# The softmax layer's value products in four pieces of one key tile each

### What does this kernel compute?

```python
q, k, v = (split_heads(h @ w.T) for w in (wq, wk, wv))   # 16 heads of 16
scores = jnp.einsum('bhtc,bhkc->bhtk', q, k) * scale
scores = jnp.where(causal, scores, -jnp.inf)
attn = jax.nn.softmax(scores, axis=-1)
out = jnp.einsum('bhtk,bhkc->bhtc', attn, v)
```

### Which lines change?

In the softmax layer the eight matmuls of a half become two pieces of four, one key tile each, and the places change: key tile 0 at u == 1 and key tile 3 at u == 3 of the group's first pair, key tile 1 at u == 0 and key tile 2 at u == 2 of its second. In the 40 slots these are 1, 3, 5, 7 and so on by tens; they were 2 and 7. Each piece waits for the masks that it needs (4, 4, 5 and 6 of the group's six). In the linear layer the pieces stay where they were, in pairs. The order of the key tiles and the signals at the end are the same.

```diff
+    PIECES = ((0, 1), (0, 3), (1, 0), (1, 2)) if softmax else ((0, 2), (0, 2), (1, 2), (1, 2))
...
-            def values(bg, G, half, par):
-
-                e.wait_ge(s["masked"], 24 * bg + 6 * G + 4 + 2 * half)
-                if half == 0:
+            def values(bg, G, piece, par):
+
+                e.wait_ge(s["masked"], 24 * bg + 6 * G + (4, 4, 5, 6)[piece])
+                if piece == 0:
                     e.wait_ge(s["v_done"], 2 * (bg + 1))
                     since(e, s["pv_copied"], 4 * bg + G)
-                for j in ((0, 3), (1, 2))[half]:
-                    for hd in range(4):
-                        gi, sl = hd // 2, hd % 2
-                        at = [1024 * gi, 1024 * gi + 640, 2048 + 256 * gi, 1024 * gi + 512][j]
-                        mm = e.matmul(pv[32 * hd:32 * hd + 32, P * j:S], vaug[par][:, j, 4 * G + hd, :],
-                                      pT[G % 2][:, sl, at:at + S - P * j], start=(j == 0), stop=(j == 2),
-                                      tile_position=(0, 32 * hd), skip_group_check=True)
-                if half == 1:
+                j = (0, 3, 1, 2)[piece]
+                for hd in range(4):
+                    gi, sl = hd // 2, hd % 2
+                    at = [1024 * gi, 1024 * gi + 640, 2048 + 256 * gi, 1024 * gi + 512][j]
+                    mm = e.matmul(pv[32 * hd:32 * hd + 32, P * j:S], vaug[par][:, j, 4 * G + hd, :],
+                                  pT[G % 2][:, sl, at:at + S - P * j], start=(j == 0), stop=(j == 2),
+                                  tile_position=(0, 32 * hd), skip_group_check=True)
+                if piece == 3:
                     mm.then_inc(s["pv_ready"], 1)
...
-                        if u == 2 and valid(bg, n):
-                            values(bg, G, p % 2, par if p >= 4 else 1 - par)
+                        for piece, where in enumerate(PIECES):
+                            if where == (p % 2, u) and valid(bg, n):
+                                values(bg, G, piece, par if p >= 4 else 1 - par)
```

### What does the profiler show before the change?

The page is one execution under the profiler, slowest core; times in us unless marked ns, Lnnn a source line. Parts: engine busy times, 40 slices in busy tenths (PEclk is TensorE's granted clock), DMA queues, the critical chain, the costliest instruction groups (busy, mean ns, idle before and its releaser), DMA issues. The chain is left out here.

```text
span 2389.1 us, 48528 instructions
## 1 busy us (share of the span) xinstructions
PE 2084.6 (87%) x14362; PEld 1574.5 (66%) x14362; DVE 1612.9 (68%) x4434; ACT 1158.0 (48%) x2161; POOL 624.3 (26%) x970
## 2 busy tenths in 40 slices
PE   3799998999999999597999999389898998989698
PEld 2566666666666666376999999356666666656476
DVE  5677777777777777254666666567777777776466
ACT  1366555556555665244333333255555555554354
POOL 2222222222222222100111111323333333333132
PEclk7799999999999999798999999799999999999678
DMA  2444444444444443395111110265555555554333
GB/s 90 76 84 96 87 86 89 82 82 83 90 98 85 90 82 64 97 197 159 36 42 46 53 35 27 61 124 103 126 110 112 124 116 118 118 106 85 133 106 114
DMA packets 117987, 221.75 MB, mean 93 GB/s; under 512 B 31628, under 2 KB 43364, under 8 KB 117604
## 3 DMA queue, kind: packets, MB, share of 16 engines
q1 hardware_dynamic: 115812, 219.79, 40.8%
q10 hardware_dynamic: 2048, 0.53, 0.1%
HBM read 85.39 MB, written 33.62 MB: 50 GB/s over the span
## 5 line engine op out<-in xcount | busy, mean ns | idle before, releaser
L576 DVE CUSTOM_DVE_ANT_0 soft_nat<-soft_nat,soft_neg_mask 128x512 f32<-128x512 f32 (+3 forms) x1024 | 483.7, 513 | 158.4 <-PE soft_nat L677 140.2
L482 ACT ACTIVATE soft_pT<-soft_st 128x512 f32<-128x512 f32 x640 | 374.6, 599 | 318.0 <-PE soft_st L695 316.3
L458 POOL TENSOR_SCALAR_AFFINE_SELECT soft_pT<-soft_pT 128x256 f32<-128x256 f32 (+1 forms) x384 | 181.0, 497 | 668.0 <-ACT soft_pT L482 643.1
L677 PE MATMUL soft_nat<-soft_pack 96*128 96x512 f32 (+3 forms) x1024 | 300.5, 355 | 61.5 <-DVE soft_mcol L576 56.0
L458 POOL TENSOR_SCALAR_AFFINE_SELECT lin_pT<-lin_pT 128x256 f32<-128x256 f32 (+1 forms) x384 | 188.0, 517 | 428.5 <-ACT lin_pT L484 211.4
L587 DVE COPY lin_pT<-lin_st 128x512 f32<-128x512 f32 x320 | 217.1, 685 | 112.7 <-PE lin_st L695 111.7
L695 PE MATMUL soft_st<-soft_pack 97*128 97x512 f32 (+3 forms) x1024 | 287.2, 342 | 4.8 <-DMA soft_pack<-soft_mrow 3.5
L677 PEld LDWEIGHTS soft_nat<-soft_pack 96*128 96x128 f32 x1024 | 171.8, 192 | 153.5 <-DVE soft_mcol L576 110.7
L484 ACT ACTIVATE lin_pT<-lin_st 128x512 f32<-128x512 f32 x320 | 187.2, 595 | 176.2 <-PE lin_st L695 176.2
L695 PE MATMUL lin_st<-lin_pack 96*128 96x512 f32 (+3 forms) x1024 | 253.9, 349 | 13.7 <-DVE lin_pT L587 13.1
L695 PEld LDWEIGHTS lin_st<-lin_pack 96*128 96x128 f32 x1024 | 157.9, 190 | 63.2 <-issue 33.5
(11 more groups left out here) (222 smaller groups left out, 4339.6 us busy)
## 6 DMA issues: line engine op xcount, KB each, us to landing
soft_pack<-soft_split SPq DMA_DIRECT2D x768, 64.0 KB, 2.4
lin_pack<-lin_split SPq DMA_DIRECT2D x768, 64.0 KB, 2.4
soft_ln_x<-in_x SPq DMA_DIRECT2D x16, 512.0 KB, 3.6
soft_xres<-in_x SPq DMA_DIRECT2D x16, 512.0 KB, 3.5
x_after<-soft_xres SPq DMA_DIRECT2D x16, 512.0 KB, 2.6
comp_raw<-in_b SPq DMA_DIRECT2D x32, 256.0 KB, 4.6
comp_raw<-in_a SPq DMA_DIRECT2D x32, 256.0 KB, 4.4
ffn_x<-x_after SPq DMA_DIRECT2D x16, 512.0 KB, 4.0
```

Source lines behind the costliest of these rows:

```text
L458: e.affine_select(out=part, in_=part, pattern=[[0, part.shape[1]], [1, P]], compare_op=ALU.is_ge, fill=0.0, base=0, channel_multiplier=-1) ...
L482: e.activation(dst, bank[:], ACT.Exp, scale=float(HD) ** -0.5).then_inc(s[f"exp{i}_done"], 1)
L576: mm = e.tensor_tensor_reduce(bank[:, at:at + keys], bank[:, at:at + keys], neg_mask[:, S - keys:S], 1.0, LOWEST, ALU.add, ALU.max, cols[: ...
L677: mm = e.matmul(bank[:, at:at + keys], pack[0:MAX_ROW, 0, hd, P * t:P * t + P], pack[0:MAX_ROW, 1, hd, 0:keys], start=(i == 0), stop=True, ...
```

### How fast was the old version?

| what | value |
|---|---|
| median of 3 runs | 2397.6 us |
| profiled execution, own time | 2390.83 us |
| its span in the profile | 2389.1 us |
| granted TensorE clock, mean | 0.939 |
| TensorE busy, 100 to 880 us (softmax attention) | 720.79 of 780 us |
| VectorE busy, same stretch | 582.08 us |
| ScalarE busy, same stretch | 455.38 us |
| GpSimd busy, same stretch | 205.03 us |

### What did the forecast say?

In the softmax stage TensorE was taken as nearest to a bound, coupled to VectorE by two score banks. Terms of +8, +10 and -11 us summed to +7 us, giving 2405 us, range 2376 to 2430 us.

### What happened to the run time?

The edit cost 4.6% of the run time.

The kernel took 2509.2 us (median of 4 runs, 2502.43 to 2517.13) against 2395.1 us of the kernel before in the same rounds: a ratio of 1.046, with a 95% interval of 1.0408 to 1.0511. It is 114 us slower. The profiled execution took 2512.5 us, span 2510.8 us. The last value product of the softmax layer started at 973.5 us before and at 1091.6 us after: 118.1 us of the 121.7 us between the two profiled spans (2389.1 and 2510.8 us) lie in that stage.

What follows compares the result with a forecast made beforehand.

Steps and rivals of the forecast that it cites:

- more switches of the array's column layout: TensorE, softmax stage: two more switches per group into or out of the four-head layout, 128 at 0.06 us, +8 us.
- a wait for the copy of the previous group: First piece must follow ScalarE's copy out of the bank: up to 0.55 us, at most 17.6 us, counted +10 us.
- less starvation by smaller bursts: VectorE less starved, then less behind: a fifth off TensorE's about 54 us of waits for the maxima, -11 us.
- The step that failed: Softmax stage: value products are the same work after the change, 2048 matmul records, 165.5 us busy; no term for the row.
- The strongest way to the other side: Evenly spread bursts halve the 54 us, the copy's wait only replaces waits for the maxima: +8 - 27, 2379 us.

### Why was the prediction wrong?

The prediction was 2405 us with a range of 2376 to 2430 us; the kernel took 2509 us. The change cuts the value products (exponentials times values) of a group of four heads from two halves into four pieces and moves them; the prediction listed three terms for that: more switches of the array's column layout (+8 us), a wait for the copy of the previous group (+10 us), and less starvation by smaller bursts (-11 us).

**The step that failed, and the main cause: the wait for the row of maxima was put at nothing.** The prediction took the products as work that can be moved for the price of the switches and of the copy; nothing in it asked what they had been covering. In every pair of heads TensorE transposes the maxima at the third of the five units (u == 2); ScalarE scales them and sends the row by DMA; the scores in key order need it at the first unit of the next pair. The half of the products at u == 2 stood in that round trip. With its largest part, key tile 0, moved ahead to u == 1, TensorE reached those scores some 1.5 us after the send instead of 2.5 us. The row takes about 2.2 us, and at one place (slot 15 of the 40) 3.8 to 4.7 us in every second body, where a 512 KB load is issued beside it. TensorE's waits for the row rose from 3.5 to 38.0 us. With that piece alone put back the kernel took 2420.9 us, 88 us less than the change, but this takes away the wait for the copy too. With all pieces in their new places and the row sent one unit earlier it took 2451.4 us and waited 0.3 us for the row: 58 us of the 114 go with the late row, its share of the clock included. With the products left in two halves and these moved ahead it took 2586.2 us; with four pieces that stay behind the transpose it took 2426.8 us. So the place costs 80 us or more and the cut 23 to 28 us.

**The clock was left out.** Behind longer waits the granted clock fell to 1.2 GHz more often: 6.30 us a body at that level against 1.58 us, half of the increase right behind the waits for the row (slots 15 to 18), half behind waits for the maxima (slots 4 to 7). At half speed this is worth at most (6.30 - 1.58) / 2 x 16 = 38 us over the 16 bodies. Of the third to fifteenth body it fell at slot 15 in the seven in which the wait for the row was 2.2 to 3.2 us and in no other; with the 512 KB load moved one pair later these waits were 0.9 to 1.2 us, and it fell there in one of 13 bodies. The Trainium skill tells of the same pattern in "TensorE: Matmul & The Clock Gate", section "HAM oscillation — how this bites in real kernels": a wait for a DMA in each turn of a loop lets the clock gate close each time. The trace agrees in the pattern, in those seven bodies. No run changed the clock alone, so its size rests on the rows.

**The wait for the copy: right mechanism, a size too small.** The prediction had it at up to 17.6 us in 32 groups and counted 10 us net, as it would only replace waits for the maxima. The profile after has 17.0 us (1.5 before) in 34 waits, and the waits for the maxima did not shrink to make up for it. Before, the copy ran until 511.35 us, 0.55 us after TensorE had passed its scores at 510.80. The timeline after shows one of the waits:

```profile
472.02 0.50 PE L697 MATMUL soft_st<-soft_pack 97*128 97x128 f32 x2
472.19 0.59 ACT L516 ACTIVATE soft_oT<-soft_pv 128x512 f32<-128x512 f32 x1
472.83 1.06 PE L711 MATMUL soft_pv<-soft_pT,soft_vaug 128*32 128x512 f32 x8 [0.30 <-ACT soft_oT L516]
...
473.83 0.50 PE L679 MATMUL soft_nat<-soft_pack 96*128 96x512 f32 x1
```

**The switches: half of their cost.** The prediction took 0.06 us each, from the overlap at the end of a half, for 128 switches, +8 us. Start to start, the four pieces took 1.00 us (472.83 to 473.83, 512 columns), and 0.35, 0.78 and 0.57 us for 128, 384 and 256 columns, 2.70 us for a group, where two halves of 1.22 us took 2.44 us: 0.26 us a group, 17 us over 64 groups. A group has two blocks of products more, and each brings a change into the four-head layout and one out of it: 256 changes, not 128, of about 0.065 us. So the price of one change was near, and the count was half. The rows do not tell the way in from the way out. The rows of a piece:

```profile
503.43 0.16 PEld L711 LDWEIGHTS soft_pv<-soft_pT,soft_vaug 128*32 128x32 f32 x8 [0.19 <-issue]
503.44 0.42 PE L711 MATMUL soft_pv<-soft_pT,soft_vaug 128*32 128x128 f32 x8
...
503.79 0.42 PEld L721 LDWEIGHTS soft_gen<-top_ident,soft_oT 128*128 128x128 f32 x4 [0.20 <-issue]
```

"TensorEngine Tiling (Array Packing)" of the Trainium skill, section "Key Properties", says that a change of the tiling mode drains TensorE; the trace agrees, with the weight loads idle for 0.19 us before such a piece and 0.20 us behind it, of which the matmuls lose less.

**Smaller bursts: a gain that did not arrive.** The prediction took a fifth off the waits for the maxima (-11 us). With the four pieces spread over the third and fourth unit only, they fell by 12 us, from 56.0 to 44.1 us. In the change itself they stayed at 56.5 us, and VectorE stood longer behind TensorE (140.2 to 241.7 us). That TensorE was held up by the row and the copy is not enough to explain it: with key tile 0 put back both of those waits were gone, and the waits for the maxima still came to 54.5 us. Why the gain fails with the wider spread stays open. The strongest way to the other side, 2379 us, rested on the same gain, and did not occur.

The terms together, from the rows: row 34.5, clock up to 38, switches 17, copy 15.5, idle before the scores in query order 3.0 us; that is at most 108 us of the 121.7 us between the two profiled executions (114 us between the medians). At least 14 us have no row here. How the loss divides exactly between waiting and clock stays open too: no run has the same waits at another clock.

### What carries over to other kernels?

Before work is moved forward in an engine's stream, ask what it stood in front of: a block of matmuls between the start of a round trip (transpose, scale, DMA) and its consumer is cover, even where the profile shows no wait for that trip. The margin can be read before the change: the time from the send to the consumer's start (2.5 us here) less the trip's own time (about 2.2 us) leaves 0.3 us, and the move took 1 us. A wait list that has 3.5 us in 12 waits for such a row, as that of the kernel before had, is a warning that the margin is thin, not a sign that it does not matter.

### What did the runs show of the hardware?

- A 4 KB row sent by ScalarE's queue let its consumer start 1.8 to 2.7 us later in quiet cases, 3.8 to 4.4 us later with a 512 KB load issued 0.06 to 0.08 us after it (4.7 us with the load 0.26 us before it), and 1.8 us later with the load issued 0.3 us after it. A quarter of a microsecond between the two issues went with more than 2 us of landing time. With the load moved one pair later, the row at the old place took 2.6 to 2.9 us, and the one that the load now preceded by 0.5 us took 3.4 to 3.9 us.
- With key tile 0 at u == 1 or u == 2, one unit apart, TensorE spent 6.30 or 2.10 us of a body at the lower clock. In the change every stretch at the lower level in the third to fourteenth body began during or right behind a wait of 1.7 to 2.9 us, in a stage in which TensorE is 89% busy; in the kernel before the waits there were 1.3 to 1.6 us.
- A further block of matmuls in the four-head column layout, with its change in and its change out, cost 0.13 us of TensorE's stream (0.26 us for two more in a group), with the same columns computed.
